# Four blank-row stores issued between the first two tiles' spreads

## The edit

The store of blank rows is no longer issued in one go at the start of iteration 1 (`CLEAR_AT`). Its four pieces are issued in iterations 3 and 4, which hold the scans of tiles 0 and 1: in each, one piece behind spread 5 and one behind spread 7. The bytes, the source and the wait of ScalarE are the same.

```diff
-        BIAS_AT, CLEAR_AT = 5, 1
+        BIAS_AT = 5
...
-            def store_blank():
+            def store_blank(n):
 
+                first = n * CLASSES // 4
                 sp.wait_ge(s["unlisted_ready"], 2)
-                for first in range(0, CLASSES, CLASSES // 4):
-                    sp.dma_start(sorted_dram[first * STRIDE:(first + CLASSES // 4) * STRIDE]...[0:P],
-                                 unlisted[:, 0:ROW].unsqueeze(1).broadcast_to([P, CLASSES // 4, ROW])).then_inc(s["blank_stored"], 16)
+                sp.dma_start(sorted_dram[first * STRIDE:(first + CLASSES // 4) * STRIDE]...[0:P],
+                             unlisted[:, 0:ROW].unsqueeze(1).broadcast_to([P, CLASSES // 4, ROW])).then_inc(s["blank_stored"], 16)
...
                 for t, p, b in tile(3):
                     ...
                     spread_value(5, t, p)
+                    if t < 2:
+                        store_blank(2 * t)
...
                 for t, p, b in tile(3):
                     spread_value(7, t, p)
+                    if t < 2:
+                        store_blank(2 * t + 1)
...
-            run_pipeline(step, {CLEAR_AT: store_blank, BIAS_AT + 1: store_bias, ROWS_AT: load_last_rows})
+            run_pipeline(step, {BIAS_AT + 1: store_bias, ROWS_AT: load_last_rows})
```

More of the change, by code:

```diff
@@ L572, in _ @@
             sp.dma_start(b1_raw, ins["L0_ffn_b1"]).then_inc(s["more_in"], 16)
-            def store_blank():
+            def store_blank(n):
+                first = n * CLASSES // 4
                 sp.wait_ge(s["unlisted_ready"], 2)
-                for first in range(0, CLASSES, CLASSES // 4):
-                    sp.dma_start(sorted_dram[first * STRIDE:(first + CLASSES // 4) * STRIDE].rearrange("(k r) c -> r k c", r=STRIDE)[0:P],
-                                 unlisted[:, 0:ROW].unsqueeze(1).broadcast_to([P, CLASSES // 4, ROW])).then_inc(s["blank_stored"], 16)
+                sp.dma_start(sorted_dram[first * STRIDE:(first + CLASSES // 4) * STRIDE].rearrange("(k r) c -> r k c", r=STRIDE)[0:P],
+                             unlisted[:, 0:ROW].unsqueeze(1).broadcast_to([P, CLASSES // 4, ROW])).then_inc(s["blank_stored"], 16)
             def store_bias():
```

## The computation

```python
def step(S, inps):                                   # attention: scan over time
    rt, kt, vt, dt = inps
    kv = kt[..., :, None] * vt[..., None, :]
    o = jnp.einsum('bhk,bhkv->bhv', rt, S + u[None, :, :, None] * kv)
    S = dt[..., None] * S + kv
    return (S, o)
...
gate_scores = jax.nn.softmax(gate_logits, axis=-1)   # experts
topk_val, topk_idx = jax.lax.top_k(gate_scores, TOP_K)
...
for e in range(E):
    h = jnp.einsum('btd,hd->bth', x, W1[e]) + b1[e]
    a, b = jnp.split(h, 2, axis=-1)
    g = a * jax.nn.sigmoid(b)
    eo = jnp.einsum('bth,dh->btd', g, Wo) + bo
    out = out + eo * comb[..., e:e + 1]
```

## Baseline

| | before |
|---|---|
| median of 3 runs | 774.23 us (771.28 to 774.37) |
| span of the profiled execution | 759.4 us |
| VectorE (DVE) busy | 626.5 us, 82% of the span |
| TensorE (PE) busy | 657.6 us, 87% |
| GpSimd (POOL) busy | 533.9 us, 70% |
| ScalarE (ACT) busy | 476.7 us, 63% |
| blank store, issues 1 to 4 start | 18.1 to 20.5 us |
| blank store, issue to landing, shortest, median, longest | 4.7, 8.5, 11.3 us |

### Its profile

How to read it: one execution, slowest core, us unless ns; L and a number is a source line. 1 busy time by engine, 2 the same in 40 slices (tenths; PEclk the granted TensorE clock), 3 DMA queues, 4 the chain that set the end, 5 groups by cost and what they waited for, 6 DMA issues and landing times. The chain is left out here.

```text
span 759.4 us, 14150 instructions
## 1 busy us (share of the span) xinstructions
PE 657.6 (87%) x3705; PEld 514.2 (68%) x3705; DVE 626.5 (82%) x1408; ACT 476.7 (63%) x1167; POOL 533.9 (70%) x623
## 2 busy tenths in 40 slices
PE   3666899999999798989697888449999999999995
PEld 1433677677777565767475776328888888888884
DVE  5389999999999999989999647648777777777774
ACT  3556678989999686978684576614444444444442
POOL 4467657988888767899868863767656565555656
PEclk9999899999999999999999898659999999999999
DMA  4998889899999767889788488864553443434420
GB/s 116 250 138 134 100 129 134 114 154 151 139 150 148 110 106 107 160 152 153 149 151 153 119 231 169 213 189 118 85 85 58 76 73 64 79 67 71 79 49 2
DMA packets 104899, 93.50 MB, mean 123 GB/s; under 512 B 16252, under 2 KB 84439, under 8 KB 104695
## 3 DMA queue, kind: packets, MB, share of 16 engines
q1 hardware_dynamic: 87446, 77.62, 57.3%
q0 software_dynamic: 16176, 12.75, 9.7%
q10 hardware_dynamic: 1200, 2.23, 0.9%
HBM read 34.03 MB, written 25.61 MB: 79 GB/s over the span
## 5 line engine op out<-in xcount | busy, mean ns | idle before, releaser
L1876 POOL DMA_INDIRECT out<-res,index x91 | 141.3, 1553 | 90.2 <-DVE res L1946 72.2
L781 POOL TENSOR_TENSOR rs_prod<-rT,state_rows 128x512 f32<-128x512 f32 x128 | 138.8, 1092 | 46.8 <-DVE state_rows L1407 45.3
L1402 DVE TENSOR_TENSOR kv<-key,v_spread 128x512 f32<-128x512 f32 x128 | 84.3, 669 | 7.9 <-DMA v_spread<-vT 6.3
L1849 ACT ACTIVATE sig<-ps_a 128x256 f32<-128x256 f32 x91 | 35.0, 385 | 82.2 <-PE ps_a L1780 69.0
L1407 DVE TENSOR_TENSOR_SCAN state_rows<-decay,state_rows,kv 128x512 f32<-128x512 f32 x64 | 79.9, 1269 | 0.2
L1407 DVE TENSOR_TENSOR_SCAN state_rows<-decay,kv 128x512 f32<-128x512 f32 x64 | 76.0, 1207 | 0.2
L1913 DVE SCALAR_TENSOR_TENSOR half<-ps_b,xg,sig 128x256 f32<-128x256 f32 x91 | 44.0, 483 | 32.7 <-ACT sig L1851 32.7
L1185 PEld LDWEIGHTS ps_k<-w,gel 128*128 128x128 f32 x512 | 59.8, 196 | 13.2 <-issue 11.0
L1851 ACT ACTIVATE sig<-ps_b 128x256 f32<-128x256 f32 x91 | 35.0, 384 | 50.6 <-PE ps_b L1780 50.6
L1185 PE MATMUL ps_k<-w,gel 128*128 128x128 f32 x512 | 62.7, 282 | 1.2 <-ACT gel L1023 1.2
L1906 DVE SCALAR_TENSOR_TENSOR ps_a<-ps_a,xg,sig 128x256 f32<-128x256 f32 x91 | 44.3, 487 | 22.3 <-ACT sig L1849 22.3
(11 more groups left out here) (320 smaller groups left out, 2011.7 us busy)
## 6 DMA issues: line engine op xcount, KB each, us to landing
v_spread<-vT SPq DMA_DIRECT2D x128, 256.0 KB, 5.4
xg<-sorted_scratch SPq DMA_DIRECT2D x91, 130.0 KB, 2.2
xin<-in_L_attn_x SPq DMA_DIRECT2D x16, 256.0 KB, 6.4
x<-in_L_attn_x SPq DMA_DIRECT2D x16, 256.0 KB, 5.5
out<-x SPq DMA_DIRECT2D x16, 256.0 KB, 6.4
sorted_scratch<-gel SPq DMA_DIRECT2D x4, 910.0 KB, 8.5
tokens_scratch<-h SPq DMA_DIRECT2D x12, 256.0 KB, 5.9
stage<-tokens_scratch SPq DMA_DIRECT2D x16, 128.0 KB, 4.9
```

Source lines behind the costliest of these rows:

```text
L781: pool.tensor_tensor(rs_prod[:, p, idx % 4], rT[p][:], state[idx][:, p * NT:(p + 1) * NT], ALU.mult).then_inc(s["rs_ready"], 1)
L1402: dve.tensor_tensor(kv[idx % 2][:], key[:], v_spread[idx % SPREADS][:], ALU.mult).then_inc(s["kv_ready"], 1)
L1876: pool.indirect_dma_start(out_rows, bass.IndirectOffsetOnAxis(ap=index[k % RESULTS][:, i:i + 1], axis=0), res[k % RESULTS][:, i, :], None, ...
```

## A guess before measuring

The prediction took the DMA queue before the first scans and VectorE's fixed order as the bound: 5 us paid for the pieces, less 1 us at the start and 1 us absorbed later, 774.2 + 3 = 777.0 us, range 771.0 to 783.0.

## On the chip

The kernel now needs 1.4% more time.

The changed kernel takes 785.84 us (median of four runs, 781.71 to 790.05) against 774.3 us (771.28 to 776.37) for the kernel before beside it: 11.5 us more by medians; the ratio of the runs is 1.0139 (10.8 us), 95% interval 1.0098 to 1.0179 (7.6 to 13.9 us). That is under 2%, but clear of the noise, slower, and outside the range of 771 to 783 us.

A forecast was written before the change was run, and what follows sets the result against it.

The forecast's parts named there:

- The term for slack: Tiles 0 and 1: of the pieces' 11 us, 1.5 us vanish in tile 0 and 4.5 us in tile 1; 5 us paid.
- The early store costs hardly anything: Before the change, from 20 to 30 us: the store's 11 us of DMA fall where VectorE has little to do.
- 1 us comes back at the start: First spreads: removing the early store returns 1 us of the 2.32 us wait for the second spread.
- Tile 0's pieces cost 4 of their 5.5 us: Tile 0, first two pieces: little slack between spreads, so 1.5 us vanish and 4 us are paid.
- Tile 1's pieces cost 1 of their 5.5 us, because kvs stand further apart: Second tile scanned, last two pieces: kvs stand further apart, so only 1 us of 5.5 us is paid.
- Later small waits absorb 1 us: After the pieces: later small waits of VectorE absorb 1 us of the 5 us paid.

## Review

### Why the prediction was wrong

The kernel takes 11.5 us more (785.84 against 774.3 us), and the forecast was 3 us more. The cause is the cost that the prediction named, paid nearly in full: the store needs 11 us of all DMA engines (4 x 910 KB at 331 GB/s). It was moved from a stretch where nothing waits for those engines into one where the spreads of v already fill them to 0.87 to 0.93, and VectorE, which cannot go on without its spread, waits some 9 us longer for spreads before it reaches tile 3. With each piece stored twice the time rose by another 8 to 9 us, to 795.16 us, and tile 3 began another 10.9 us later.

The failed step is the term for slack: of the 11 us I let 6 us vanish (1.5 us of tile 0's pieces, 4.5 us of tile 1's) and counted 5 us as paid. Going point by point:

- **The early store costs hardly anything: right.** With it gone, the DMA engines are 0.06 busy from 20 to 30 us, and kv 1 of tile 0 starts at 38.41 instead of 38.51 us.
- **1 us comes back at the start: wrong, in the end nothing did.** Of the 2.32 us wait ahead of the second kv most was not the store's tail: it is 1.85 us without the store, behind a first kv that starts 0.4 us later. The half microsecond between these two kvs (2.53 us apart instead of 3.02) is gone at the third, which now waits 0.61 us for its spread and starts at 42.60 instead of 42.00 us.
- **Tile 0's pieces cost 4 of their 5.5 us: probably too little.** Moved alone they took 7.3 us by medians (782.43 against 775.1 us), 5.7 us by the ratio of 1.0074, and 5.5 us at tile 3 in the trace, at or above their whole transfer time; but the interval of the ratio, 3.4 to 8.1 us, holds 4 too.
- **Tile 1's pieces cost 1 of their 5.5 us, because kvs stand further apart: too little.** The eight kvs of tile 1 take 21.4 us before, those of tile 0 21.3 us, so on the whole they do not stand further apart. Moved alone the pieces cost 2.3 us (777.38 us), so some slack was there. With tile 0's pieces also moved they cost 3.4 to 4.2 us by the times and 3.7 us at tile 3; that tile 0's pieces use up the slack fits this, but the intervals are too wide to show it.
- **Later small waits absorb 1 us: possible, not shown.** From the first kv of tile 3 to the start of the expert block the three profiled kernels with all four whole pieces between the spreads need 398.2, 399.0 and 400.3 us; the other five profiles need 400.8 to 403.3 us. So 1 to 3 us may have been absorbed, but with one profile for nearly every kernel this stays open.

What should have been read is the rate, not the gaps. I took the distance between a spread's landing and its use as room. But spreads took 5 to 9 us to land in that stretch, two to three and a half times their own transfer time of some 2.5 us. The DMA share was 0.93 from 50 to 60 us while only 132 GB/s moved. Spreads alone run at 96 to 109 GB/s, so the eight of a tile need 19 to 22 us of all DMA engines (an estimate from this rate), and a tile takes 21.3 us. A stage with two nearly full resources has little room for 11 us more on either; about a tenth of the engines' time over the two tiles, 4 us (an estimate from shares of 0.87 to 0.93), was the most that could vanish, and at tile 3 all but 1 to 2 us of the 11 had been paid.

Neither the issuing engine nor its queue is the cause. With the same pieces issued by ScalarE on its own queue the kernel took 785.23 us, and tile 3 began at 109.08 us, with SyncE's pieces at 108.77. With the early store kept and a seventh of its bytes stored again at the same four places it took 778.72 us (3.6 us more), though SyncE was held about 2 us each time. The Trainium skill says in "DMA: Bandwidth & Descriptors", section "Issuing engines are not separate DMA queues", that transfers started by different engines run on the same 16 DMA engines, and that starting them elsewhere saves only the issue time; by that rule the issue from ScalarE should not take the delay away, and it did not.

Open is why a seventh of the bytes cost 3.6 us (2.5 to 5.7) and not 1.6; each added transfer may cost about 0.5 us beyond its bytes, but no run separates that. From the seventh to the whole pieces the transfer time rises by 9.4 us and the kernel's time by 7.9 us. So a fixed part of some 2 us and a price of 0.8 us for each us of transfer (estimates from these two runs) fit as well as full payment, and that the 11.5 us come out so near to 11.0 may be chance. Bytes and rows rose together in all runs and are not separated either. Open too is where the rest of the 11.5 us lies: the one traced execution of the changed kernel, the quickest of four, is 9.2 us late at tile 3 and 6.0 us at the start of the expert block, against a second profile of the kernel before; with the pieces issued by ScalarE it is 9.5 and 8.4 us, and with every piece stored twice 20.0 and 17.6 us.

The profiled spans (779.9 against 759.4 us) suggest 20.5 us and mislead. That execution of the kernel before lacked stalls of ScalarE, 12 to 17 us together, that a second profile of it (774.2 us) and every profile of the other kernels have (with the pieces issued by ScalarE the longest is put down to no releaser).

### What to carry to other kernels

Before a transfer is spread over a busy stage, work out the stage's DMA time from its own rate (bytes of one iteration over the GB/s that the slices show at full share) and compare it with the length of the iteration: where they are nearly equal, expect an added transfer to be paid for most of its time (here 9 to 10 us at tile 3 for 11 us of transfer), also when it is cut in four. A burst in a stretch where nobody waits for DMA cost nothing here that its removal gave back, even at 331 GB/s and a full share; leave it there. And when a profile's span is well below the fastest timed run (759.4 against 771.28 us here), take a second profile before you subtract spans.

### What the runs showed of the hardware

The DMA engines can be full at very different rates: at a share of 1.05 they moved 331 GB/s when they stored rows from 128 partitions to DRAM, and in slices at 0.9 or more only 96 to 109 GB/s when they spread 16 partitions of SBUF over 128. The Trainium skill says in "SBUF — State Buffer", section "Door 1: The DMA port swizzle", that DMA bandwidth depends on how many of the 16 SBUF ports the partitions reach, and its formula puts the 16 partitions of a spread, which start at a multiple of 16, on four of them; an estimate from the 435 GB/s that the Trainium skill gives there is then 109 GB/s for the spread, and the slices at full share show 96 to 109. No run here changed the source partitions, so this cause is not shown.

How long an issue holds its engine does not follow the bytes. Half of the 128 issues of a spread in the kernel before held SyncE 0.56 us or less, the longest 3.4 us. The pieces, issued right behind spreads, held it 1.75 to 2.3 us for 130 KB and 2.0 to 3.3 us for 910 KB. Issued by ScalarE on its own queue, two pieces of 910 KB held it 2.03 and 1.76 us and the two later ones 0.38 and 0.40 us, although the DMA engines were 0.84 to 0.97 busy. What sets the hold, no run separates.

At the start of the expert block ScalarE stood still for some 15 us in two or three pieces that the profile puts down to "remote", after the change (14.8 us) and in the second profile of before (17.1 us) alike. What it waits for is not resolved here.
